# Fourth powers of one quad as a GpSimd product, with new instruction orders, in a ternary-weight feed-forward kernel

### What does this kernel compute?

```python
def ternary_weight(w):                      # groups of 64
    wg = w.astype(bfloat16).reshape(-1, 64)
    scale = clip(mean(abs(wg), -1, keepdims=True), 1e-8, None)
    return (clip(round(wg / scale), -1, 1) * scale).reshape(w.shape)

y = einsum('bct,bcd->bdt', x, cond[itok]) + fside[itok][:, :, None]   # 32 x 64 x 512
h = square(relu(einsum('bsd,hd->bsh', y, ternary_weight(W_fc))))      # hidden 2048
hn = h * rsqrt(mean(square(h), -1, keepdims=True) + eps)              # needs fourth powers of relu
out = x + einsum('bsh,dh->bsd', hn, ternary_weight(W_proj))
```

### Which lines change?

The fourth powers of quad 2 are computed by a `tensor_tensor` product on GpSimd instead of a squaring on ScalarE; GpSimd then issues the second adding DMA as before. The orders on ScalarE, VectorE and TensorE are changed in many places: the start (bias, condition, y), the places of `absolute`, `scale`, `relu`, `fourth` and `high`, and the number and places of the warming matmuls (20 before, 22 after). The bias products of y now stand between the products of the two row tiles instead of behind both. The last residual addition and its store are made in two halves for the second row tile. Cut to its core:

```diff
+    OUTPUTS = [(0, slice(0, T)), (1, slice(0, T // 2)), (1, slice(T // 2, T))]
...
-            for m in range(MT):
-                sp.wait_ge(rows_ready, m + 1)
-                sp.dma_start(out[m * P:(m + 1) * P, :], x_sb[:, m, :]).then_inc(stored, 16)
+            for k, (m, cols) in enumerate(OUTPUTS):
+                sp.wait_ge(rows_ready, k + 1)
+                sp.dma_start(out[m * P:(m + 1) * P, cols], x_sb[:, m, cols]).then_inc(stored, 16)
...
             pool.dma_start(h[:, 0, :, :], h[:, 1, :, :], accum_op=ALU.add).then_inc(added, 16)
-            pool.wait_ge(fourth_ready, 3)
+            pool.wait_ge(h_lo_ready, 3)
+            nc.gpsimd.tensor_tensor(h[:, 2, :, :], h[:, 2, :, :], h[:, 2, :, :], ALU.mult).then_inc(fourth_by_pool, 1)
+            pool.wait_ge(fourth_by_pool, 1)
             pool.wait_ge(added, 16)
             pool.dma_start(h[:, 0, :, :], h[:, 2, :, :], accum_op=ALU.add).then_inc(added, 16)
...
             digit(7)
+            relu(1)
             digit(8)
-            relu(1)
             widen(7)
+            high(1)
             square(1)
-            high(1)
             digit(9)
+            relu(2)
             fourth(0)
-            relu(2)
+            square(2)
             widen(9)
-            square(2)
             digit(10)
             relu(3)
             fourth(1)
             square(3)
             widen(10)
             digit(11)
-            fourth(2)
             high(3)
             widen(11)
             digit(12)
...
+            absolute(11)
             scale(9)
-            absolute(11)
             difference(10)
             scale_direct(9)
             low(1)
             level(11)
+            scale(10)
             absolute(12)
-            scale(10)
             difference(11)
             high(2)
             low(2)
             scale_direct(10)
+            scale(11)
             level(12)
-            scale(11)
             difference(12)
...
-            for m in range(MT):
+            for m, cols in OUTPUTS:
                 dve.wait_ge(acc_full, m + 1)
...
-            idle(2)
+            idle(1)
             means(3)
+            idle(1)
             first_product(0, 0)
...
             first_product(6, 0)
+            means(10)
             first_product(6, 1)
-            means(10)
...
             squares(3, 0, first=True)
+            squares(3, 2)
+            projection(10, 0)
+            squares(3, 3)
             squares(3, 1)
-            projection(10, 0)
             projection(10, 1)
             projection(10, 2)
-            squares(3, 3)
-            squares(3, 2)
             projection(10, 3)
```

More of the change, by code:

```diff
@@ L200, in build_adaln_ffn @@
         fourth_ready = sem("fourth_ready")
+        fourth_by_pool = sem("fourth_by_pool")
         added = sem("added")
@@ L268, in _ @@
                 sp.dma_start(x_sb[:, m, :], x_tiles[:, m, :]).then_inc(x_in[m], 16)
-            for m in range(MT):
-                sp.wait_ge(rows_ready, m + 1)
-                sp.dma_start(out[m * P:(m + 1) * P, :], x_sb[:, m, :]).then_inc(stored, 16)
-            sp.wait_ge(stored, 16 * MT)
+            for k, (m, cols) in enumerate(OUTPUTS):
+                sp.wait_ge(rows_ready, k + 1)
+                sp.dma_start(out[m * P:(m + 1) * P, cols], x_sb[:, m, cols]).then_inc(stored, 16)
+            sp.wait_ge(stored, 16 * len(OUTPUTS))
         @block.gpsimd
@@ L351, in _, with biases, condition @@
             act.wait_ge(small_in, 16)
[L352 to L359, removed]
-            for m in range(MT):
+            def biases():
+                act.wait_ge(onehot8_ready, 1)
+                for b in range(B):
+                    nc.scalar.activation(bias_rhs[:, b, :], small_sb[0:N_SUBJ, S_SIDE:S_COND].bitcast(F32), ACT.Copy,
+                                         scale=onehot8[:, b:b + 1]).then_inc(bias_step, 1)
+                act.wait_ge(bias_step, B)
+                nc.scalar.copy(bias_hi[:, :, :], bias_rhs[:, :, :]).then_inc(bias_step, 1)
+            def condition(m):
+                act.wait_ge(dve_consts, 3)
                 act.wait_ge(picked, m + 1)
@@ L365, in _ @@
                                    cond_sel[rows, m, :]).then_inc(cond_ready, 1)
+            biases()
+            condition(0)
+            condition(1)
             digit(0)
-            digit(1)
             y_high(0)
             y_high(1)
+            digit(1)
             y_low(0)
@@ L492, in _, with condition_product @@
             cond = small_sb[:, S_COND:].bitcast(F32).rearrange("p (d n) -> p d n", n=N_SUBJ)
-            for m in range(MT):
+            def condition_product(m):
                 dve.wait_ge(cond_step, 3 + m)
@@ L497, in _, with condition_sum @@
                                         ALU.mult).then_inc(cond_step, 1)
+            def condition_sum(m):
                 dve.wait_ge(cond_step, 4 + m)
@@ L500, in _, with bias_low @@
                                         ).then_inc(picked, 1)
+            def bias_low():
+                dve.wait_ge(bias_step, B + 1)
+                nc.vector.tensor_tensor(bias_lo[:, :, :], bias_rhs[:, :, :], bias_hi[:, :, :].bitcast(F32),
+                                        ALU.subtract).then_inc(bias_lo_ready, 1)
+            condition_product(0)
+            condition_sum(0)
+            condition_product(1)
+            bias_low()
             absolute(0)
-            dve.wait_ge(bias_step, B + 1)
-            nc.vector.tensor_tensor(bias_lo[:, :, :], bias_rhs[:, :, :], bias_hi[:, :, :].bitcast(F32),
-                                    ALU.subtract).then_inc(bias_lo_ready, 1)
+            condition_sum(1)
             level(0)
@@ L512, in _ @@
             scale_direct(0)
-            scale(1)
             level(2)
@@ L516, in _ @@
             difference(2)
+            scale(1)
             level(3)
@@ L528, in _ @@
             scale_direct(4)
+            absolute(7)
             level(6)
-            absolute(7)
+            absolute(8)
             difference(6)
-            absolute(8)
             level(7)
@@ L536, in _ @@
             level(8)
+            absolute(9)
             difference(8)
-            absolute(9)
             scale(7)
@@ L582, in _ @@
                 dve.wait_ge(x_in[m], 16)
-            for m in range(MT):
+            for m, cols in OUTPUTS:
                 dve.wait_ge(acc_full, m + 1)
-                nc.vector.scalar_tensor_tensor(out=x_sb[:, m, :], in0=acc_ps[:, m, :], scalar=rinv[:, m:m + 1],
-                                               in1=x_sb[:, m, :], op0=ALU.mult, op1=ALU.add).then_inc(rows_ready, 1)
+                nc.vector.scalar_tensor_tensor(out=x_sb[:, m, cols], in0=acc_ps[:, m, cols], scalar=rinv[:, m:m + 1],
+                                               in1=x_sb[:, m, cols], op0=ALU.mult, op1=ALU.add
+                                               ).then_inc(rows_ready, 1)
         @block.tensor
@@ L590, in means @@
             def means(c):
+                if c == 0:
+                    pe.wait_ge(dve_consts, 8)
                 pe.wait_ge(abs_ready, c + 1)
@@ L671, in idle, with y_product @@
                     nc.tensor.matmul(warm_ps, warm[:, 0:P], warm[:, :], start=True, stop=True)
-            def y_product(m):
+            def y_product(m, bank):
                 pe.wait_ge(x_in[m], 16)
                 pe.wait_ge(cond_ready, 2 * (m + 1))
-                for t in range(TILES):
+                for t in (2 * bank, 2 * bank + 1):
                     col = t * ROWS + m * P
-                    nc.tensor.matmul(y_ps[:, col:col + P], x_sb[:, m, t * P:(t + 1) * P], cond_w[:, m, :],
-                                     start=(t % 2 == 0 and m == 0), stop=False, skip_group_check=True)
+                    mm = nc.tensor.matmul(y_ps[:, col:col + P], x_sb[:, m, t * P:(t + 1) * P], cond_w[:, m, :],
+                                          start=(t % 2 == 0 and m == 0), stop=(t % 2 == 1 and m == 1),
+                                          skip_group_check=True)
+                if m == 1:
+                    mm.then_inc(y_mm, 1)
             def y_bias(bank):
+                pe.wait_ge(ones_ready, 1)
+                pe.wait_ge(bias_step, B + 1)
+                pe.wait_ge(bias_lo_ready, 1)
                 for bias in (bias_hi, bias_lo):
[L683 to L687, removed]
+                    nc.tensor.matmul(y_ps[:, bank * 512:(bank + 1) * 512], ones8_r[:, :],
+                                     bias[:, :, :].rearrange("n b c -> n (b c)").unsqueeze(1).to_broadcast(
+                                         [N_SUBJ, 2, ROWS]), start=False, stop=False, skip_group_check=True)
             def y_remainder(bank):
@@ L697, in _ @@
             pe.wait_ge(dve_consts, 1)
-            idle(14)
-            y_product(0)
-            pe.wait_ge(dve_consts, 8)
+            idle(13)
+            y_product(0, 0)
+            y_product(0, 1)
+            idle(2)
+            y_bias(0)
             means(0)
-            y_product(1)
+            idle(1)
```

(10 more changed lines are left out.)

### What does the profiler show before the change?

One profiled execution on the slowest core, in us unless ns is written; L12 is line 12 of the kernel. 1 busy time (PEld: TensorE's weight loads), 2 busy tenths in 40 slices (PEclk: granted clock), 3 DMA queues, 4 the chain that ended last, 5 costly groups with the idle time before them and its releaser, 6 DMA issues.

```text
span 58.2 us, 879 instructions; the slowest of 8 cores (57.4 to 58.2 us)
## 1 busy us (share of the span) xinstructions
PE 51.5 (88%) x303; PEld 39.2 (67%) x306; DVE 48.7 (84%) x86; ACT 42.0 (72%) x51; POOL 10.4 (18%) x24
## 2 busy tenths in 40 slices
PE   1999978994999999999999979999999999999700
PEld 0333656362977989997988959685878788588400
DVE  4379865685999999999999999999999998991730
ACT  4718422875899999999999999999999993500000
POOL 2999992000000000000000000006001400004000
PEclk9999999999999999999999999999999999999995
DMA  0799999999999999999995000000790295000054
GB/s 0 184 248 145 139 152 152 128 175 156 158 180 152 166 173 166 177 177 169 172 186 107 3 11 0 0 0 6 152 208 0 45 208 107 0 0 0 0 204 156
DMA packets 2884, 6.64 MB, mean 114 GB/s; under 512 B 320, under 2 KB 576, under 8 KB 2880
## 3 DMA queue, kind: packets, MB, share of 16 engines
q0 software_dynamic: 2160, 5.24, 56.6%
q1 hardware_dynamic: 720, 1.35, 8.4%
HBM read 9.21 MB, written 0.52 MB: 167 GB/s over the span
## 4 chain that ended last, share of the span: by engine, by line
ACT 40%; DMA 25%; issue 14%; PE 8%; DVE 4%; POOL 4%; POOLq 0%; ACTq 0%
DMA w_raw<-w_all 17%; ACT w_tern L302 16%; DMA h<-h 8%; ACT z_relu L316 6%; PE acc_ps L663 6%; ACT h L323 5%; ACT wt L309 5%; ACT h L340 4%; POOL w_raw L277 3%; ACT h_hi L344 3%; DVE x_sb L585 1%; PE gram_ps L632 1%; DVE fold_sb L446 1%; DVE w_diff L425 1%; DVE fold_sb L450 1%
## 5 line engine op out<-in xcount | busy, mean ns | idle before, releaser
L302 ACT ACTIVATE w_tern<-w_diff 128x1024 int16<-128x1024 bf16 (+2 forms) x13 | 16.1, 1248 | 3.5 <-DVE w_diff L425 3.5
L612 PE MATMUL z_ps<-y_hi,wt 128*128 128x256 f32 x64 | 16.8, 299 | 0.1
L612 PE MATMUL z_ps<-y_lo,wt 128*128 128x256 f32 x64 | 15.6, 282 | 0.0
L612 PEld LDWEIGHTS z_ps<-y_hi,wt 128*128 128x128 f32 x64 | 12.2, 190 | 1.1 <-ACT wt L309 0.7
L612 PEld LDWEIGHTS z_ps<-y_lo,wt 128*128 128x128 f32 x64 | 12.2, 191 | 0.1
L425 DVE TENSOR_TENSOR w_diff<-w_raw,w_level 128x1024 int16<-128x1024 int16 (+2 forms) x13 | 10.5, 809 | 0.1
L596 PE MATMUL mean_ps<-w_abs,block_mean 128*128 128x256 bf16 (+2 forms) x50 | 8.7, 296 | 2.0 <-DVE w_abs L412 1.8
L439 DVE TENSOR_TENSOR wt<-w_tern,w_level 128x1024 fp32r<-128x1024 int16 (+2 forms) x9 | 10.4, 1160 | 0.0
L649 PE MATMUL acc_ps<-wt,h_hi 128*128 128x512 f32 x24 | 9.7, 405 | 0.0
L649 PE MATMUL acc_ps<-wt,h_lo 128*128 128x512 f32 x24 | 9.4, 392 | 0.0
L309 ACT CAST wt<-w_tern 128x1024 fp32r<-128x1024 bf16 (+2 forms) x8 | 7.9, 984 | 0.9 <-DVE w_tern L432 0.9
(11 more groups left out here) (60 smaller groups left out, 56.5 us busy)
## 6 DMA issues: line engine op xcount, KB each, us to landing
w_raw<-w_all POOLq DMA_DIRECT2D x4, 512.0 KB, 21.7
w_raw<-w_all POOLq DMA_DIRECT2D x7, 256.0 KB, 11.7
h<-h POOLq DMA_DIRECT2D x2, 512.0 KB, 4.5
x_sb<-x SPq DMA_DIRECT2D x2, 256.0 KB, 5.4
out<-x_sb SPq DMA_DIRECT2D x2, 256.0 KB, 2.1
small_sb<-small SPq DMA_DIRECT2D x1, 291.0 KB, 3.0
w_raw<-w_all POOLq DMA_DIRECT2D x2, 128.0 KB, 6.6
```

Source lines behind the costliest of these rows:

```text
L302: nc.scalar.activation(part(w_tern, c).bitcast(I16), part(w_diff, c).bitcast(BF16), ACT.Tanh, scale=DIGIT_SCALE).then_inc(digit_ready, 1)
L612: mm = nc.tensor.matmul(z_ps[:, q % 2, j * ROWS:(j + 1) * ROWS], fc_stationary(q, j, t), y[:, t, :], start=(t == 0 and y is y_hi), stop=(t ...
```

### What were the times without the change?

| | |
|---|---|
| time, median of 3 runs | 60.33 us (60.09 to 60.58) |
| the profiled execution's own time | 60.01 us |
| its span, slowest core (cores 57.4 to 58.2) | 58.2 us |
| TensorE matmul busy | 51.5 us (88%) |
| VectorE busy | 48.7 us (84%) |
| ScalarE busy | 42.0 us (72%) |
| GpSimd busy | 10.4 us (18%) |
| the chain that ended last, by engine | ACT 40%, DMA 25%, issue 14%, PE 8%, DVE 4%, POOL 4% |

### What was expected?

The prediction took the chain through quad 2's fourth powers and adding DMA to TensorE's last block as the bound; plus 0.9 us for the DMA, perhaps 0.2 for contention, minus 0.3 for the rest gave 61.1 us, range 59.6 to 62.3.

### Faster or slower?

The edit cost 2.8% of the run time.

The changed kernel takes 61.61 us (median of 4, 61.23 to 62.08) beside 60.21 us (median of 4, 59.79 to 60.58) for the kernel before in the same rounds, 1.40 us more. The ratio is 1.0285 (95% interval 1.0231 to 1.0338), worth 1.7 us (1.4 to 2.0). Ratios are taken over executions in the chip's faster state alone, so they need not equal those of the medians, and the profiled execution of the third experiment, with a granted clock of 0.55 to 0.59 on all cores and 87.2 us, is in none of them and its trace is not used.

The account below looks back on a forecast made before the run.

Parts of the forecast that it names:

- the path that the forecast priced, the adding DMA: Quad 2's fourth powers, 4.50 us adding DMA, two folds, gram products, last projection: all move 0.9 us later with the DMA.
- The product can't start earlier than the squaring it replaces, and takes longer: On GpSimd: starts only after VectorE's subtraction for quad 2 at 43.39; estimated 2.1 us, replacing 1.05 us on ScalarE.
- the slope of two small iotas: About 0.8 ns per further column GpSimd writes: 1.0 us for 1,024 columns, 2.5 us if two reads cost the same.
- The later issue of the adding DMA: On GpSimd: product ends at about 45.6, adding DMA starts at 45.8 instead of 44.89, 0.9 us later.
- plus 0.9 us for the DMA, perhaps 0.2 for contention: Two added terms: later adding DMA, and VectorE's operations perhaps waiting while GpSimd reads and writes 128x1024 fp32.
- ScalarE's last widening: Starts at 49.23; comes later if VectorE waits for GpSimd, at most by about the product's length.
- ScalarE's free microsecond: The 1.05 us of work taken from ScalarE gives little back, since its last tanh waits for VectorE.
- Its last tanh: On ScalarE: waits for VectorE's difference, which ends at 46.32, with VectorE doing as much work as before.
- The new orders and the split store, put at minus 0.3 us: Closable TensorE gaps of 0.2 to 0.4 us each are absorbed; store at most 0.2 us either way; the rest minus 0.3.

Follow-up runs that it names:

- the third experiment: Changed kernel without the second adding DMA, product kept on GpSimd: 61.62, 62.25, 62.59 and 87.2 us beside 59.96, ratio 1.0327; run again 61.77 us, ratio 1.0292.

### Why was the prediction right in direction and range, and where it missed?

The forecast was slower, with a chance of 0.55, and 61.1 us in a range of 59.6 to 62.3, 0.8 us above the kernel before; the kernel took 61.61 us, 1.4 us above it by the medians and 1.7 us (1.4 to 2.0) by the ratio of 1.0285. The main cause of the measured outcome is that VectorE's next operation with two inputs in SBUF is held up until GpSimd's product is nearly done: the scaling of 128x1024 that falls into the product takes 2.38 us instead of 0.68 us, everything behind it in VectorE's order comes 1.7 us later, and with it the fold, for which TensorE's last block waits. From the subtraction of quad 2 to the fold it takes 8.78 us instead of 7.26 to 7.36. The proof is a pair of runs: with the product kept and the second adding DMA removed, that stretch stayed at 8.78 us and the kernel at a ratio of 1.029; with the DMA still removed and a fill of about the same length (2.36 us against 2.27), which reads nothing, in the product's place, the stretch was 7.08 us and the ratio 0.9985. The direction was reached partly by luck: the path that the forecast priced, the adding DMA, is not the one that set the time, but lies only some 0.3 us below it.

- **The product can't start earlier than the squaring it replaces, and takes longer: right.** Both wait for the subtraction of quad 2. The forecast took 2.1 us for the product, between bounds of 1.0 and 2.5 from the slope of two small iotas; it took 2.27 us. The later issue of the adding DMA was put at 0.9 us; it was 3.89 - 2.73 = 1.16 us. Of the 0.26 us more, 0.17 is the product's greater length and 0.1 the gap from its end to the issue, 0.30 us where 0.2 was allowed. The Trainium skill's GPSIMD Engine Reference (section "Elementwise — side-by-side cycle accounting") gives about 2.6 cycles per element for a two-input `tensor_tensor` at 1.2 GHz, an estimate of 2.2 us for 1,024 elements; the trace agrees with 2.27 us.
- **The step that failed: "plus 0.9 us for the DMA, perhaps 0.2 for contention".** That VectorE's operations may wait for GpSimd was named but mis-sized, and added to the DMA's delay where the two run in parallel. The hold-up cost 1.70 us in VectorE's order, of which 0.2 to 0.3 us went into the wait for the DMA that stood ahead of the fold before, so that about 1.5 us arrived. ScalarE's last widening, which the forecast let come later by at most about the product's length but left out of its sum, came 1.8 us later (8.88 to 8.90 us after the subtraction instead of 7.06 to 7.07). The DMA path alone would have moved the fold by 1.2 us (with a fill of 2.36 us in the product's place, which holds nothing up, the stretch was 8.46 to 8.54 us against 7.26 to 7.36 before, and the ratio 1.0203). The fold follows the longer, and that is VectorE. The SBUF — State Buffer page of the Trainium skill (section "Who interferes with whom") says that a VectorE instruction with two SBUF inputs contends with a GpSimd instruction that reads SBUF, and not with one that only writes it. The traces agree with that rule in three operations: the scaling with two SBUF inputs was held (2.38 us), the level operation with its input in PSUM was not (0.69 us inside the product), and the fill held nothing (0.68 us). That it is the reads, and not another trait of the product, rests here on the fill alone, which differs from the product in its kind and shape too.
- **ScalarE's free microsecond gives nothing back: right.** ScalarE waited 1.67 us for the held scaling instead. Its last tanh waited 0.82 us for VectorE's difference, as forecast.
- **The new orders and the split store, put at minus 0.3 us: not seen.** With the squaring back on ScalarE and all else kept, the ratio was 1.0044 (1.0004 to 1.0083), some 0.3 us on the slow side. In the changed kernel the subtraction of quad 2 started at a median of 41.60 us against 41.62, and from the start of the second row tile's residual addition to the end it took 3.2 us, with one store as with two.
- **One order made the stretch longer, which the forecast passed over.** The change puts the two-input scaling ahead of the level operation. With the product in the old order the level ran first, undisturbed, and the scaling lost 1.1 us instead of 1.7; there the adding DMA set the fold, 8.43 to 8.50 us after the subtraction, and the kernel took 61.25 us beside 59.96 (ratio 1.0242, 1.0131 to 1.0353). The 0.3 us between the two orders show in the stretch; in the kernels' times they are within the intervals.

### What carries over to other kernels?

Before work goes to an idle GpSimd, list what VectorE has in its order during the time it will take: here the first one to start there with two SBUF inputs waited until GpSimd's product was nearly done, and as VectorE's order was full, 1.5 of its 1.7 us reached the fold. Then look at all paths that the move lengthens and take the longest, not their sum: here both cost over a microsecond, and removing either left most of the loss in place. The microsecond freed on ScalarE, which waits for VectorE, was worth nothing.

### What did the runs show that was not expected?

- The hold-up is nearly exact: with 0.68 us as its own time, the held scaling starts 46.87 - 0.68 = 46.19 us, 0.14 us before the product's end at 46.33, and 0.14 us before it in the old order too (45.23 against 45.37). It shows as a long operation, not as idle time, so a table of waits doesn't name it; the mean of its group rose from 652 to 867 ns.
- The hold-up did not reach an operation that was already running. VectorE's scaling straight to fp32r, which also has two SBUF inputs, started at 43.88, 0.18 us ahead of the product's record, and took its usual 0.68 us. The product took 2.27 us; it had this overlap in every run, so no run shows whether it was itself held at its start.
- GpSimd fills fp32 at 2.36 us for 2,700 columns, 0.87 ns a column, while its product of two inputs took 2.27 us for 1,024, 2.2 ns a column.
